# Row sums of a causal softmax: from ScalarE's accumulator to columns of ones in the product with the values

## Chip, cores and metric

One Trainium2 chip, all 8 of its cores, in one program. The metric is the device time in microseconds of the slowest core, as a median over runs. Each core computes 512 of the 4096 tokens; the cores exchange nothing.

## What is computed

```
xn  = layernorm(x)                                 # x: (4, 1024, 512), no gain or bias
q, k, v = split(xn @ Wqkv + bqkv)                  # 16 heads of 32
scores = q @ k.T / sqrt(32) - (i - j) * slope_h    # slope_h = 2**(-h/2), -inf for j > i
s   = softmax(scores) @ v  ->  @ Wo + bo
g   = silu(rmsnorm(W_down @ (silu(W_gate @ xn) * (W_up @ xn))))   # weights FP4, groups of 128
out = x + s * g                                    # 512 -> 1408 -> 512
```

## The kernel before, in words

Two cores share a batch: each takes every other tile of 128 queries (`QT` = 4 tiles) and needs all `NT` = 8 tiles of keys and values. Every f32 operand of a large product is split into two f16 parts, hi and lo, and each product is three matmuls (hi hi, hi lo, lo hi). In a split ScalarE writes hi (`unit_to_hi`, L848) and VectorE lo (`unit_to_lo`, L1012 or L1014).

The prologue, to about 50 us, normalises the tokens, turns them (`xT`) and computes the values of all heads into `vals`: for each key tile and head 32 columns hi (ScalarE, L901) and 32 columns lo (VectorE, L1085) beside each other.

Then follows a loop of 64 steps and a tail of two, a step `s` being one head `h = s // 4` and one query tile. The tiles come in the order 0, 3, 1, 2, with 256, 1024, 512 and 768 keys. All engines walk the same steps, each in an order written out by hand; an engine runs its instructions in program order and waits on semaphores:

- TensorE: scores of step s+2 (L744), transposes of the probabilities of step s-1 in units of up to 512 keys (`transposes`, L651, into the two banks `pt`), the product with the values of step s-2 (`times_values`, L764), and in between pieces of other products that a planner (`fill_plan`, by cost and due time) lays over the steps: gate and up, the down product `y` (L659), queries and keys of the next group of heads, and the turning and decoding of FP4 weights (`turn_weights`, L680). A unit can't be filled before the unit two earlier has been read (`unit_free`).
- VectorE: adds the distances to the scores and takes the row's extreme (`masked_max`, L1068), then the lo halves of step s-1, its share of the FFN items, once per head `head_out` (L1076, L1079), and bit operations on the packed weights (`decode`, L1037 to L1050).
- ScalarE: `exponent` (L874) of step s, then the hi halves of step s-1 (L848), then its reads of the FFN items (L860 to L933).
- GpSimd: lo halves of some items (L525, L533, L578), the diagonals of weight scales (`lay_scales`, L552), and `head_out` (L561 to L570), which scales a head's output and adds the bias of the values.
- SyncE's queue fetches operands and, for each head, lays queries and keys out four times (`q4`, `k4`).

The change lies in this: in the kernel before, the exponential writes the row's sum as well, through ScalarE's accumulator, into `sums`; the hardware runs that as a second instruction, ACTIVATION_READ_ACCUMULATOR, behind the exponential, with the same line number. `times_values` multiplies each block of 128 probabilities, hi and then lo, as the stationary operand with 64 columns of `vals`, hi and lo of one head, and sums over the key blocks in PSUM (`ops`, one bank, 64 columns for each query tile): 40 matmuls per head. `head_out` of VectorE, at the second step of the next head, waits for all of them, adds the hi and lo columns into `ored` and releases the bank (`o_read`), for which TensorE waits before the next head's first product (L757); then it inverts the sums (`rsum_done`). `head_out` of GpSimd multiplies the inverse by 1/P_SCALE, because the turned probabilities carry that scale and `sums` doesn't, and then the output.

Of the kernel before, what the change touches and what calls it, by code (L numbers as in the profile page):

```python
# [17 lines left out]
ALU = mybir.AluOpType  # L18
ACT = mybir.ActivationFunctionType
AX = mybir.AxisListType  # L20
F32 = mybir.dt.float32
F16 = mybir.dt.float16
# [3 lines left out]
P = 128  # L26
CORES = 8
HEADS, DH = 16, 32
# [9 lines left out]
P_SCALE = 4096.0  # L38
# [69 lines left out]
def gated_attention_ffn(nc, x, wqkv, colb_t, bv, wo, bo, gu_packed, gu_scales, dn_packed, dn_scales,  # L108
# [3 lines left out]
    NT = S // P  # L112
    QT = NT // 2
    TQ = QT * P
    GU_T = gu_packed.shape[1]
    FT = GU_T // 2
    F = FT * P
# [7 lines left out]
    TILE = [i for n in range(QT // 2) for i in (n, QT - 1 - n)]  # L125
# [12 lines left out]

    batches = [("gu", t, min(4, GU_T - t), KT) for t in range(0, GU_T, 4)]
    GU_BATCHES = len(batches)  # L140
    batches += [("dn", g, DN_T, min(4, FT - g)) for g in range(0, FT, 4)]
    scale_at = [0]
    for _, _, no, ng in batches:
        scale_at.append(scale_at[-1] + no * ng)
    first_dec = [0]
    for _, _, _, ng in batches:
        first_dec.append(first_dec[-1] + ng)
# [73 lines left out]
    def units_of(s):  # L221

        w = WIDTH[s % QT]
        return [(unit["p", s, n], (prob_base(s) + n) % 4, 4 * n, min(512, w - 512 * n) // P)
                for n in range(UNITS_OF[s % QT])]

    with ExitStack() as ctx:
        def sb(name, shape, dt):
            return ctx.enter_context(nc.sbuf_tensor(name, shape, dt))

        def sem(name):
            return ctx.enter_context(nc.semaphore(name))

        def psum(name, cols):
            return ctx.enter_context(nc.psum_tensor(name, [P, cols], F32))
# [5 lines left out]
        wo_sb = sb("wo_sb", [P, 2, KT, D], F16)  # L241
        wgu_sb = sb("wgu_sb", [P, RING, 2, KT, 4 * P], F16)
        xT = sb("xT", [P, 2, KT, S], F16)
        vals = sb("vals", [P, NT, HEADS * 2 * DH], F16)
        vals_v = vals[:, :, :].rearrange("p t (h c d) -> p t h c d", h=HEADS, c=2)

        h_region = sb("h_region", [P, KT * 3 * D], F32)
        wqkv_in = h_region[:, :].rearrange("p (k n) -> p k n", k=KT)

        assert TQ == D and FT <= 3 * KT  # L250
        HT_PLACE = sorted(range(3 * KT), key=lambda n: n % 3 != 2)
        hT = [h_region[:, n * TQ:(n + 1) * TQ].bitcast(F16).rearrange("p (c t) -> p c t", c=2)
              for n in HT_PLACE[:FT]]
# [10 lines left out]
        scores_of = [scores_sb[:, sum(WIDTH[:k]):sum(WIDTH[:k + 1])] for k in range(QT)]  # L264
        qk_nat = sb("qk_nat", [P, 2, 2, TQ + S], F16)
        q4 = sb("q4", [P, 2, TQ], F16)
        k4 = sb("k4", [P, 2, S], F16)
# [5 lines left out]

        code_region = sb("code_region", [P, GU_T * D // 8], U32)
        gu_in = code_region[:, :].rearrange("p (t w) -> p t w", t=GU_T)
        dn_in = code_region[:, 0:DN_T * F // 8].rearrange("p (t w) -> p t w", t=DN_T)
# [4 lines left out]
        ored = sb("ored", [P, QT, DH], F32)  # L281
# [7 lines left out]
        rstd = sb("rstd", [P, NT], F32)  # L289
        neghalf = sb("neghalf", [P, NT], F32)  # L290
        mn = sb("mn", [P, 4], F32)
        sums = sb("sums", [P, 2, QT], F32)
        rsum = sb("rsum", [P, QT], F32)
        rscale = sb("rscale", [P, QT], F32)
        ssq = sb("ssq", [P, QT], F32)
        rbase = sb("rbase", [P, QT], F32)
        rr = sb("rr", [P, QT], F32)
# [3 lines left out]
        shorts = psum("shorts", 512)  # L301
        slots = (shorts, longs)
        pt = [psum(f"pt{i}", 512) for i in range(2)]
        ops = psum("ops", QT * 2 * DH)
        work = [psum(f"work{i}", 512) for i in range(2)]

        out_bank = [shorts[:, :], longs[:, 0:512], longs[:, 512:1024], work[len(items) % 2][:, :]]
# [19 lines left out]
        const_done = sem("const_done")  # L327
# [20 lines left out]
        exp_done = sem("exp_done")  # L348
# [3 lines left out]
        unit_used = sem("unit_used")  # L352
        o_read = sem("o_read")
        rsum_done = sem("rsum_done")
        rscale_done = sem("rscale_done")
        o_norm = sem("o_norm")
        o_biased = sem("o_biased")

# [27 lines left out]
        out_t = out.rearrange("(t p) d -> p t d", p=P)  # L386
        xoT = xT[:, :, :, 0:TQ]
        own = xT[:, :, :, :].rearrange("p c k (n two t) -> p c k n two t", two=2, t=P)
# [30 lines left out]
        def qk_place(i):  # L419

            g, part = divmod(i, 3)
            cols = {0: slice(TQ, TQ + 512), 1: slice(0, TQ), 2: slice(TQ + 512, TQ + 1024)}[part]
            return g % 2, cols, 0 if part == 1 else 1, g
# [4 lines left out]
        def dec_dst(d):  # L428

            k = batch_of[d]  # L430
            kind, first, _, _ = batches[k]
            g = d - first_dec[k]
            return [wgu_sb[:, k % RING, c, g, 0:dec_width(d)] if kind == "gu" else wdn_sb[:, c, first + g, :]
                    for c in range(2)]
# [4 lines left out]
        def _(sp):  # L439
# [22 lines left out]
            sp.dma_start(gu_in, gu_packed.bitcast(U32)).then_inc(gu_loaded, 16)  # L462
            sp.dma_start(scales_in[:, 0:GU_T * KT], gu_scales).then_inc(scales_loaded, 16)
            sp.dma_start(scales_in[:, GU_T * KT:], dn_scales).then_inc(scales_loaded, 16)
            sp.dma_start(dist[:, :], dist_t).then_inc(dist_in, 16)
# [44 lines left out]
        def _(pool):  # L510
# [47 lines left out]
            def head_out(h):  # L558

                pool.wait_ge(rsum_done, h + 1)  # L560
                nc.gpsimd.tensor_scalar(rscale[:, :], rsum[:, :], 1.0 / P_SCALE, None,  # L561
                                        ALU.mult).then_inc(rscale_done, 1)
                pool.wait_ge(rscale_done, h + 1)
                pool.wait_ge(o_read, h + 1)
                place = xo[:, :, h * DH:(h + 1) * DH]
                nc.gpsimd.tensor_tensor(place, ored[:, :, :], rscale[:, :].unsqueeze(2).broadcast_to([P, QT, DH]),
                                        ALU.mult).then_inc(o_norm, 1)
                pool.wait_ge(o_norm, h + 1)
                pool.wait_ge(bias_done, 1)
                nc.gpsimd.tensor_tensor(place, place, bv_sb[:, h * DH:(h + 1) * DH].unsqueeze(1).broadcast_to(  # L570
                    [P, QT, DH]), ALU.add).then_inc(o_biased, 1)
# [68 lines left out]
        def _(pe):  # L640
# [112 lines left out]
            def times_values(s):  # L753
                h, n = divmod(s, QT)
                i = TILE[n]
                if n == 0 and h >= 1:
                    pe.wait_ge(o_read, h)  # L757
                dst = ops[:, i * 2 * DH:(i + 1) * 2 * DH]
                for u, place, b0, blocks in units_of(s):
                    pe.wait_ge(unit_lo, split_no[u] + 1)  # L760
                    for b in range(blocks):
                        t = b0 + b
                        for c in range(2):
                            mm = nc.tensor.matmul(dst, pt_sb[:, place, c, b * P:(b + 1) * P],  # L764
                                                  vals[:, t, h * 2 * DH:(h + 1) * 2 * DH],
                                                  start=(t == 0 and c == 0), stop=(t == 2 * i + 1 and c == 1))
                    mm.then_inc(unit_used, 1)

# [68 lines left out]
        def _(act):  # L837
# [31 lines left out]
            def exponent(s):  # L869
                h, n = divmod(s, QT)  # L870
                act.wait_ge(max_done, s + 1)
                if n == 0 and h >= 2:
                    act.wait_ge(rsum_done, h - 1)
                nc.scalar.activation(scores_of[n], scores_of[n], ACT.Exp, bias=mn[:, s % 4:s % 4 + 1], scale=-1.0,  # L874
                                     accum_out=sums[:, h % 2, TILE[n]:TILE[n] + 1]).then_inc(exp_done, 1)

            def dec_to_hi(d):

# [102 lines left out]
        def _(dve):  # L981
            def token_stats(j):
                dve.wait_ge(x_in[j], 16)
                tiles = X_LOADS[j]
                for t in tiles:
                    nc.vector.bn_stats(stats[:, t, :], x_buf[:, t, :]).then_inc(bn_done, 1)
                for t in tiles:
                    dve.wait_ge(bn_done, t + 1)
                    nc.vector.bn_aggr(mv[:, t, :], stats[:, t, :]).then_inc(mv_done, 1)
                dve.wait_ge(mv_done, tiles[-1] + 1)  # L990
                a, e = tiles[0], tiles[-1] + 1
                nc.vector.tensor_scalar(base[:, a:e], mv[:, a:e, 1], X_SCALE ** -2, LN_EPS * X_SCALE ** -2,
                                        ALU.mult, ALU.add).then_inc(base_done, 1)
# [78 lines left out]
            def head_out(h):  # L1072
                dve.wait_ge(unit_used, (h + 1) * H_UNITS)
                if h >= 1:
                    dve.wait_ge(o_norm, h)
                nc.vector.tensor_reduce(ored[:, :, :], ops[:, :].rearrange(  # L1076
                    "p (i c d) -> p i d c", i=QT, c=2), AX.X, ALU.add).then_inc(o_read, 1)
                dve.wait_ge(exp_done, (h + 1) * QT)
                nc.vector.reciprocal(rsum[:, :], sums[:, h % 2, :]).then_inc(rsum_done, 1)  # L1079

            def read(kind, i):
                bank = bank_of((kind, i))
# [48 lines left out]

            nc.vector.memset(neghalf[:, :], -0.5).then_inc(const_done, 1)
            nc.vector.memset(pt_sb[:, 0, 0, :], 0.0).then_inc(const_done, 1)
            token_stats(0)
            token_stats(1)
            normalise(0)
# [130 lines left out]
```

## Time and profile before

| | |
|---|---|
| median of 3 runs | 262.74 us (262.07 to 262.77) |
| the profiled execution's own time | 263.36 us |
| its span on the slowest core, core 3 | 261.6 us (other cores 259.3 to 261.2) |
| DMA | 17.28 MB, mean 66 GB/s, 23.1% of the engines' span on queue 1 |
| chain that ended last | PE 69%, ACT 11%, DVE 7%, issue 6%, DMA 3%, POOL 2% |

A row of the trace gives an engine, a line of the kernel, an operation, the tiles written and read, the shape of the output and of the first input, and durations. PE is TensorE, PEld its weight loads, DVE VectorE, ACT ScalarE, POOL GpSimd. PEclk is the granted clock of TensorE as a share of its full 2.4 GHz; the other level is 1.2 GHz. The span is cut from the first to the last instruction of a core; the device time holds 1.8 us more around it.

### The profile page before, as it was taken

How to read it: one execution, taken by the hardware profiler on the slowest of the kernel's cores; microseconds unless marked ns; L12 is line 12 of the kernel's file. 1: busy time of each engine (PE TensorE's matmuls, PEld its weight loads, DVE VectorE, ACT ScalarE, POOL GpSimd, SP SyncE). 2: the span in 40 equal slices, each digit the busy share in tenths (PEclk: the TensorE clock that was granted, in tenths of full speed). 3: DMA queues.
4: the chain of work that ended last, by engine and by line, in shares of the span. 5: the costliest groups of instructions: out<-in, count | busy, mean ns of one | idle time of the engine just before them, and what ended most of it. 6: DMA issues, size and time to landing. Idle time of an engine off the chain costs nothing.

```text
span 261.6 us, 5547 instructions; the slowest of 8 cores (259.3 to 261.6 us)
## 1 busy us (share of the span) xinstructions
PE 243.7 (93%) x1931; PEld 144.0 (55%) x1931; DVE 195.6 (75%) x429; ACT 180.3 (69%) x378; POOL 127.3 (49%) x157
## 2 busy tenths in 40 slices
PE   6398989999897999999999999999999999999993
PEld 2134544456564655666675666665566656666541
DVE  4476976677798898877788978787879668777335
ACT  2414257668978888976887987968787679678320
POOL 1012978816677277543153955647140240305783
PEclk9869999999999999999999999999999999999999
DMA  6998401310202010232010120202033110400004
GB/s 165 297 298 182 109 3 30 91 42 21 51 11 60 4 50 16 61 98 60 12 50 23 40 60 5 60 3 63 2 97 139 49 44 17 158 5 4 3 0 160
DMA packets 14763, 17.28 MB, mean 66 GB/s; under 512 B 3088, under 2 KB 9360, under 8 KB 14608
## 3 DMA queue, kind: packets, MB, share of 16 engines
q1 hardware_dynamic: 14736, 16.93, 23.1%
q8 instruction: 16, 0.26, 0.4%
q14 instruction: 11, 0.09, 0.2%
HBM read 9.58 MB, written 1.05 MB: 41 GB/s over the span
## 4 chain that ended last, share of the span: by engine, by line
PE 69%; ACT 11%; DVE 7%; issue 6%; DMA 3%; POOL 2%; SPq 1%; ACTq 0%; DVEq 0%; POOLq 0%
PE work L659 39%; PE pt L651 11%; PE ops L764 5%; PE longs L744 3%; DMA h_region<-in_wqkv 3%; DVE pt_sb L1014 3%; ACT scores_sb L874 3%; PE pt L680 3%; ACT pt_sb L848 2%; PE work L697 2%; PE longs L778 2%; PE shorts L744 2%; ACT x_region L887 1%; PE work L778 1%; PE shorts L778 1%
## 5 line engine op out<-in xcount | busy, mean ns | idle before, releaser
L1014 DVE SCALAR_TENSOR_TENSOR pt_sb<-pt,pt_sb 128x512 f16<-128x512 f32 (+1 forms) x96 | 54.9, 598 | 28.4 <-ACT pt_sb L848 27.9
L659 PE MATMUL work<-xT,wgu_sb 128*128 128x512 f16 x264 | 64.5, 379 | 0.3 <-POOL wgu_sb L533 0.3
L874 ACT ACTIVATE scores_sb<-scores_sb,mn 128x256 f32<-128x256 f32 (+1 forms) x64 | 52.7, 824 | 2.5 <-DVE mn L1068 2.5
L848 ACT ACTIVATE pt_sb<-pt 128x512 f16<-128x512 f32 (+1 forms) x96 | 46.3, 515 | 10.4 <-PE pt L651 10.2
L651 PE MATMUL pt<-ident,scores_sb 128*128 128x128 f32 x320 | 46.3, 274 | 1.3 <-ACT x_region L887 0.6
L651 PEld LDWEIGHTS pt<-ident,scores_sb 128*128 128x128 f32 x320 | 37.1, 141 | 13.7 <-issue 4.9
L552 POOL TENSOR_TENSOR x_region<-ident,scales_in 128x512 f16<-128x512 f16 (+2 forms) x36 | 34.5, 969 | 19.3 <-DVE code_bits L1045 13.4
L659 PE MATMUL work<-xT,wqkv_sb 128*128 128x512 f16 x144 | 35.1, 379 | 0.6 <-issue 0.6
L659 PEld LDWEIGHTS work<-xT,wgu_sb 128*128 128x128 f16 x264 | 23.6, 98 | 21.7 <-issue 0.8
L1068 DVE CUSTOM_DVE_ANT_0 scores_sb<-longs,dist 128x1024 f32<-128x1024 f32 (+1 forms) x32 | 34.4, 1075 | 0.0
L659 PE MATMUL work<-wqkv_sb,h_region 128*128 128x512 f16 x132 | 31.4, 379 | 0.0
L764 PEld LDWEIGHTS ops<-vals,pt_sb 128*128 128x128 f16 x640 | 27.4, 98 | 4.5
L764 PE MATMUL ops<-vals,pt_sb 128*128 128x64 f16 x640 | 29.1, 193 | 0.0
L578 POOL TENSOR_TENSOR h_region<-th,h_region 128x512 f16<-128x512 f32 x11 | 12.8, 1163 | 33.0 <-ACT h_region L922 33.0
L659 PE MATMUL work<-wqkv_sb,xT 128*128 128x512 f16 x84 | 19.7, 385 | 1.1 <-DVE xT L1012 1.1
L659 PEld LDWEIGHTS work<-xT,wqkv_sb 128*128 128x128 f16 x144 | 13.0, 98 | 12.9 <-issue 0.8
L525 POOL TENSOR_TENSOR qk_nat<-tf,qk_nat 128x512 f16<-128x512 f32 x12 | 14.6, 1219 | 9.7 <-ACT qk_nat L867 7.6
L659 PEld LDWEIGHTS work<-wqkv_sb,h_region 128*128 128x128 f16 x132 | 12.0, 98 | 11.6
L1068 DVE CUSTOM_DVE_ANT_0 scores_sb<-shorts,dist 128x256 f32<-128x256 f32 (+1 forms) x32 | 17.5, 548 | 0.1
L744 PE MATMUL longs<-k,q 128*128 128x512 f16 x64 | 17.4, 353 | 0.0
L533 POOL TENSOR_TENSOR wgu_sb<-x_region,wgu_sb 128x512 f16<-128x512 f32 (+1 forms) x14 | 15.4, 1098 | 3.8 <-ACT wgu_sb L890 3.8
L680 PE MATMUL pt<-x_region,code_bits 128*128 128x128 f16 x132 | 13.0, 218 | 3.7 <-DVE wgu_sb L1014 2.3
(87 smaller groups left out, 343.7 us busy)
## 6 DMA issues: line engine op xcount, KB each, us to landing
k<-qk_nat SPq DMA_DIRECT2D x64, 64.0 KB, 2.0
h_region<-in_wqkv SPq DMA_DIRECT2D x12, 256.0 KB, 8.2
q<-qk_nat SPq DMA_DIRECT2D x64, 32.0 KB, 1.9
x_region<-in_x SPq DMA_DIRECT2D x3, 512.0 KB, 9.3
x_region<-in_wo SPq DMA_DIRECT2D x1, 1024.0 KB, 5.3
x_region<-in_x SPq DMA_DIRECT2D x1, 1024.0 KB, 5.2
out<-x_region SPq DMA_DIRECT2D x4, 256.0 KB, 2.2
code_region<-in_gu_packed SPq DMA_DIRECT2D x1, 704.0 KB, 9.1
```

Of the source, the lines that this page charges most:

```text
L525: nc.gpsimd.tensor_tensor(qk_nat[:, buf, 1, cols], tf[:, i % 2, :], qk_nat[:, buf, 0, cols], ALU.subtract).then_inc(qk_lo, 1)
L533: nc.gpsimd.tensor_tensor(lo, staged[:, n % 2, 0:dec_width(d)], hi, ALU.subtract).then_inc(dec_lo, 1)
L552: nc.gpsimd.tensor_tensor(diag[k % 2][:, q * n * P:(q + 1) * n * P].rearrange("p (b e) -> p b e", b=n), ident16[:, :].unsqueeze(1).broadca ...
L651: mm = nc.tensor.transpose(pt[u % 2][:, i * P:(i + 1) * P], source(i), ident[:, :])
L659: mm = nc.tensor.matmul(dst, *terms[i], start=(i == 0), stop=(i == n - 1))
L680: mm = nc.tensor.matmul(pt[u % 2][:, b * P:(b + 1) * P], codes_of, diag[k % 2][:, block * P:(block + 1) * P], start=True, stop=True)
L744: mm = nc.tensor.matmul(slots[s % 2][:, c:e], q4[:, h % 2, i * P:(i + 1) * P], k4[:, h % 2, c:e], start=True, stop=True)
L764: mm = nc.tensor.matmul(dst, pt_sb[:, place, c, b * P:(b + 1) * P], vals[:, t, h * 2 * DH:(h + 1) * 2 * DH], start=(t == 0 and c == 0), st ...
L848: nc.scalar.activation(dst, src, ACT.Copy, scale=scale).then_inc(unit_hi, 1)
L874: nc.scalar.activation(scores_of[n], scores_of[n], ACT.Exp, bias=mn[:, s % 4:s % 4 + 1], scale=-1.0, accum_out=sums[:, h % 2, TILE[n]:TILE ...
L1014: nc.vector.scalar_tensor_tensor(out=dst, in0=src, scalar=scale, in1=hi, op0=ALU.mult, op1=ALU.subtract).then_inc(unit_lo, 1)
L1068: nc.vector.tensor_tensor_reduce(scores_of[n], slots[s % 2][:, 0:WIDTH[n]], dist[:, S - WIDTH[n]:S], -SLOPES[s // QT] / QK_SCALE ** 2, 3e3 ...
```

## The change

`vals` gets two further columns per head and key tile, which hold 1.0, filled once at the start by VectorE; a head's slice has `VW` = 66 columns, and so has a query tile's row in `ops`. Column 64 of the product is then the sum of the turned probabilities, hi and lo, over the keys, with their scale. VectorE inverts it from PSUM, ahead of the reduction. The exponential has no accumulator output and no wait for `rsum_done`; the multiplication by 1/P_SCALE on GpSimd (L561) goes, with its semaphore.

```diff
@@
+    VW = 2 * DH + 2
@@
-        vals = sb("vals", [P, NT, HEADS * 2 * DH], F16)
-        vals_v = vals[:, :, :].rearrange("p t (h c d) -> p t h c d", h=HEADS, c=2)
+        vals = sb("vals", [P, NT, HEADS, VW], F16)
+        vals_v = vals[:, :, :, 0:2 * DH].rearrange("p t h (c d) -> p t h c d", c=2)
@@
-        ops = psum("ops", QT * 2 * DH)
+        ops = psum("ops", QT * VW)
+        ops_v = ops[:, :].rearrange("p (i n) -> p i n", n=VW)
@@ GpSimd, head_out
                 pool.wait_ge(rsum_done, h + 1)
-                nc.gpsimd.tensor_scalar(rscale[:, :], rsum[:, :], 1.0 / P_SCALE, None,
-                                        ALU.mult).then_inc(rscale_done, 1)
-                pool.wait_ge(rscale_done, h + 1)
                 pool.wait_ge(o_read, h + 1)
                 place = xo[:, :, h * DH:(h + 1) * DH]
-                nc.gpsimd.tensor_tensor(place, ored[:, :, :], rscale[:, :].unsqueeze(2).broadcast_to([P, QT, DH]),
+                nc.gpsimd.tensor_tensor(place, ored[:, :, :], rsum[:, :].unsqueeze(2).broadcast_to([P, QT, DH]),
                                         ALU.mult).then_inc(o_norm, 1)
@@ TensorE, times_values
-                dst = ops[:, i * 2 * DH:(i + 1) * 2 * DH]
+                dst = ops_v[:, i, :]
@@
-                                                  vals[:, t, h * 2 * DH:(h + 1) * 2 * DH],
+                                                  vals[:, t, h, :],
@@ ScalarE, exponent
                 act.wait_ge(max_done, s + 1)
-                if n == 0 and h >= 2:
-                    act.wait_ge(rsum_done, h - 1)
-                nc.scalar.activation(scores_of[n], scores_of[n], ACT.Exp, bias=mn[:, s % 4:s % 4 + 1], scale=-1.0,
-                                     accum_out=sums[:, h % 2, TILE[n]:TILE[n] + 1]).then_inc(exp_done, 1)
+                nc.scalar.activation(scores_of[n], scores_of[n], ACT.Exp, bias=mn[:, s % 4:s % 4 + 1], scale=-1.0
+                                     ).then_inc(exp_done, 1)
@@ VectorE, head_out
-                nc.vector.tensor_reduce(ored[:, :, :], ops[:, :].rearrange(
-                    "p (i c d) -> p i d c", i=QT, c=2), AX.X, ALU.add).then_inc(o_read, 1)
-                dve.wait_ge(exp_done, (h + 1) * QT)
-                nc.vector.reciprocal(rsum[:, :], sums[:, h % 2, :]).then_inc(rsum_done, 1)
+                nc.vector.reciprocal(rsum[:, :], ops_v[:, :, 2 * DH]).then_inc(rsum_done, 1)
+                nc.vector.tensor_reduce(ored[:, :, :], ops_v[:, :, 0:2 * DH].rearrange(
+                    "p i (c d) -> p i d c", c=2), AX.X, ALU.add).then_inc(o_read, 1)
@@ VectorE, start
             nc.vector.memset(pt_sb[:, 0, 0, :], 0.0).then_inc(const_done, 1)
+            nc.vector.memset(vals[:, :, :, 2 * DH:VW], 1.0).then_inc(const_done, 1)
```

## Rows read from the trace of the kernel before

**Rows 1.** The view of the cores, the slowest one.

```profile
core 3: 261.6 us, clock 0.985
```

**Rows 2.** The page's busy time of each engine, share of the span, instructions.

```profile
PE 243.7 (93%) x1931; PEld 144.0 (55%) x1931; DVE 195.6 (75%) x429; ACT 180.3 (69%) x378; POOL 127.3 (49%) x157
```

**Rows 3.** Stretches of core 3: length, busy us of each engine, PEclk, DMA share, GB/s.

```profile
60.00:102.00 42.00, 38.61 (x345) 23.53 (x342) 36.24 (x80) 36.00 (x77) 27.37 (x32) 1.00 0.12 30
102.00:156.00 54.00, 54.00 (x476) 34.15 (x475) 43.20 (x104) 45.37 (x98) 27.44 (x36) 1.00 0.18 47
156.00:182.00 26.00, 25.16 (x232) 15.58 (x229) 21.66 (x50) 20.49 (x45) 16.84 (x23) 1.00 0.14 37
182.00:246.00 64.00, 63.79 (x572) 40.66 (x571) 47.59 (x106) 47.07 (x104) 19.70 (x32) 1.00 0.17 53
```

**Rows 4.** Timeline, TensorE, 63 to 66 us: start us, us, line, operation, count.

```profile
63.22 1.89 PE L659 MATMUL work<-xT,wqkv_sb 128*128 128x512 f16 x8
65.17 0.38 PE L680 MATMUL pt<-x_region,code_bits 128*128 128x128 f16 x4
...
65.93 0.51 PE L764 MATMUL ops<-vals,pt_sb 128*128 128x64 f16 x12
```

**Rows 5.** Groups of instructions, ScalarE: count, busy us, mean ns, idle before.

```profile
L874 ACT ACTIVATION_READ_ACCUMULATOR scores_sb<-scores_sb,mn 128x1 f32 x64 | 12.2, 190 | 0.0
```

**Rows 6.** Timeline of 163 to 169 us; in brackets the idle time before.

```profile
163.38 0.60 ACT L848 ACTIVATE wqkv_sb<-pt 128x512 f16<-128x512 f32 x1 [1.83 <-PE pt L680]
...
163.87 0.61 ACT L922 CAST h_region<-th 128x512 f16<-128x512 f32 x1
...
164.38 1.15 ACT L874 ACTIVATE scores_sb<-scores_sb,mn 128x1024 f32<-128x1024 f32 x1
...
165.43 0.19 ACT L874 ACTIVATION_READ_ACCUMULATOR scores_sb<-scores_sb,mn 128x1 f32 x1
165.52 0.37 ACT L848 ACTIVATE pt_sb<-pt 128x256 f16<-128x256 f32 x1
...
165.92 0.42 DVE L1014 SCALAR_TENSOR_TENSOR pt_sb<-pt,pt_sb 128x256 f16<-128x256 f32 x1 [0.62 <-ACT pt_sb L848]
...
166.26 0.41 DVE L1076 TENSOR_REDUCE ored<-ops 128x128 f32<-128x256 f32 x1
...
166.49 1.07 PE L651 MATMUL pt<-ident,scores_sb 128*128 128x128 f32 x8 [0.20 <-DVE pt_sb L1014]
...
168.26 0.28 PE L764 MATMUL ops<-vals,pt_sb 128*128 128x64 f16 x4
```

**Rows 7.** Timeline, ScalarE: first and last of the twelve exponentials.

```profile
63.22 0.50 ACT L874 ACTIVATE scores_sb<-scores_sb,mn 128x256 f32<-128x256 f32 x1
...
240.29 0.93 ACT L874 ACTIVATE scores_sb<-scores_sb,mn 128x768 f32<-128x768 f32 x1
```

**Rows 8.** Timeline of 79 to 82 us, all engines.

```profile
79.28 1.20 POOL L578 TENSOR_TENSOR h_region<-th,h_region 128x512 f16<-128x512 f32 x1 [1.74 <-ACT h_region L922]
79.50 1.26 DVE L1050 TENSOR_SCALAR code_bits<-code_bits 128x512 uint32<-128x512 uint32 x1
...
81.51 0.38 PE L680 MATMUL pt<-x_region,code_bits 128*128 128x128 f16 x4 [1.69 <-DVE wgu_sb L1014]
```

**Rows 9.** Groups of instructions, shapes apart: TensorE, and VectorE's part of head_out.

```profile
L764 PE MATMUL ops<-vals,pt_sb 128*128 128x64 f16 x640 | 29.1, 193 | 0.0
...
L1076 DVE TENSOR_REDUCE ored<-ops 128x128 f32<-128x256 f32 x16 | 6.7, 417 | 0.7 <-PE ops L764 0.7
...
L1079 DVE RECIPROCAL rsum<-sums 128x4 f32<-128x4 f32 x16 | 2.7, 168 | 0.0
```

**Rows 10.** Stretches, line 764 alone: PE busy (count), PEld busy, PEclk, DMA.

```profile
102.00:156.00 54.00, 8.19 (x180) 7.81 (x181) 1.00 0.18 47
...
182.00:246.00 64.00, 10.63 (x236) 10.03 (x236) 1.00 0.17 53
```

**Rows 11.** Timeline of VectorE's start.

```profile
0.88 0.27 DVE L1133 MEMSET pt_sb<- 128x256 uint32 x1
...
3.71 0.69 DVE L986 BATCH_NORM_STATS2 stats<-x_region 128x6 f32<-128x512 f32 x1 [2.56 <-DMA x_region<-in_x]
```

More of the change, by code:

```diff
@@ L291, in gated_attention_ffn @@
         mn = sb("mn", [P, 4], F32)
-        sums = sb("sums", [P, 2, QT], F32)
         rsum = sb("rsum", [P, QT], F32)
-        rscale = sb("rscale", [P, QT], F32)
         ssq = sb("ssq", [P, QT], F32)
@@ L354, in gated_attention_ffn @@
         rsum_done = sem("rsum_done")
-        rscale_done = sem("rscale_done")
         o_norm = sem("o_norm")
```

## Prediction

> **What bounds the kernel now.** I read the cores first. All eight end between 259.3 and 261.6 us and the slowest is core 3 [rows 1], the one of the page, so what holds for it holds for the chip. Then the busy shares [rows 2]: TensorE has 93% of the span, VectorE 75%, ScalarE 69%, GpSimd 49%. A share is a mean over stages, so the stretches come next [rows 3]. From 102 to 156 us TensorE is busy for the whole 54.00 us, from 182 to 246 for 63.79 of 64. Only in 60 to 102 (38.61 of 42) and in 156 to 182 (25.16 of 26) does it stand still. So two thirds of the loop over heads are bound by TensorE's instruction stream: there, anything added to that stream is paid in full, and anything taken from ScalarE is worth nothing. In the other third TensorE waits for ScalarE and VectorE.
>
> How long it waits has to be read with care, because the end of a matmul is modelled. Eight matmuls of 512 columns take 1.89 us and the last of them 0.379, so they start 216 ns apart, and an idle gap behind one is shown short by the 163 ns between. At 63.22 eight of them start; 63.22 plus eight times 0.216 is 64.95, and the next matmul starts at 65.17: a gap of 0.22 us that no idle column shows [rows 4]. Going through core 3's loop by start times in this way I count 15 gaps. The stretches show 4.45 us of idle time (3.39, 0.84, 0.21 and rounding); with 15 times 0.163 hidden behind it, the gaps are at most 6.9 us. More than that no relief of ScalarE can bring.
>
> **What the change removes.** Sixty-four accumulator reads, one behind each exponential. Their row says 12.2 us of busy time, 190 ns each [rows 5], but that isn't what they cost. At 164.38 an exponential of 1.15 us starts; the read starts at 165.43, 0.10 before the exponential's end, and the next eviction at 165.52, 0.09 behind the read. Two neighbours without a read overlap as much: the eviction at 163.38 takes 0.60 and the copy behind it starts at 163.87, 0.11 before its end [rows 6]. Without the read, then, the next instruction can start where the read starts now. The saving is 0.093 us each (I take the mean of 0.09 and 0.10, rounded down), some 6 us of ScalarE's queue in all.
>
> Of these, only those count that stand between the point where ScalarE was last idle and one of TensorE's gaps. I followed each gap back. The transposes at 166.49 waited for VectorE's low half at 165.92; that for ScalarE's eviction at 165.52; and ScalarE had no idle time since 163.38, with the exponential of 164.38 in that run [rows 6]. Doing this for all 15 gaps gives twelve exponentials, those at 63.22, 66.08, 83.62, 93.14, 96.18, 157.12, 164.38, 166.93, 176.23, 179.27, 214.18 and 240.29 [rows 6, 7]. Twelve times 0.093 is **1.1 us** gained. The widest gap, 1.69 us before 81.51, gains nothing of its own: it ends behind a shift of VectorE that takes 1.26 us and lies over a GpSimd subtraction begun at 79.28 [rows 8], and no exponential stands between that and TensorE's progress before it. Bounds: 0 us if all reads are off the path, 2.3 us if each of the twelve is worth its whole 190 ns. I take 0.093, since it is measured from start to start.
>
> The exponential's wait for the reciprocal of two heads before goes too. It is due a head and a half earlier than it is asked for, and no gap goes back to it: nothing.
>
> **What it adds on TensorE.** The 640 products with the values get 66 moving columns for 64. Twelve of them take 0.51 us, the last 193 ns, so they start 29 ns apart; 512 columns give 216. A column is then (216 - 29)/448 = 0.417 ns, and two are 0.83 ns [rows 4, 9]; the granted clock is 1.00 in all of these stretches [rows 3]. Times 640 that is 0.53 us. In the two full stretches stand 180 and 236 of the products [rows 10], 0.35 us, paid in full. The other 224 stand around gaps, which take up part of it; I take half, 0.09. Together **0.44 us** lost. Bounds: 0, if something other than columns paces products as short as these; from above the nearest wider form, 128 columns: four in 0.38 us with 0.218 for the last, 54 ns apart [rows 4], 25 ns more for each product and 16 us in all. 66 columns are far nearer to 64 than to 128, so the slope decides, and the upper side is kept as rival C.
>
> The Trainium skill (TensorE: Matmul & The Clock Gate, section Back-to-back issue gap) gives, for a stream of weight loads and matmuls, about 81 ns at 128 columns and 131 at 512. By that slope two columns are 0.26 ns and the cost 0.17 us, an estimate from that page. This trace agrees with neither figure (54 and 216 ns), so the sum keeps the trace's slope.
>
> **What it moves.** On VectorE the reciprocal (168 ns) and the reduction (417 ns) change places, and the reciprocal reads the product's bank in place of a small tile [rows 9]. Their sum stays. No row shows a reciprocal from a bank; if it took twice as long, that is 0.17 us per head on VectorE, 0.4 us on the two or three heads whose end lies ahead of a gap, and as it is four elements long I take nothing. What comes later is the end of the reduction, by 0.17 us, and TensorE waits for that before the next head's first product. The reduction begun at 166.26 ends at 166.67, and that product starts at 168.26 [rows 6]. That is the tightest of the 15 handovers, with 1.6 us to spare, so nothing; if this cover were gone, the price would be 0.17 us a head. On GpSimd a small multiplication per head goes with the wait behind it; the operations left wait for the reduction's end as before, and GpSimd, idle for half of the span, hides both. The filling of the ones is some 0.3 us of VectorE at 1.15 us, by the filling ahead of it; VectorE then waits for the first tokens until 3.71 [rows 11], and TensorE's warm-up asks only for the first two fillings. Nothing. The DMA queues are untouched.
>
> **The sum.** -1.1 + 0.44 = -0.7 us against the profiled execution's 263.36 (a span of 261.6 and 1.8 around it): 262.7. The median of the runs shown lies 0.6 lower, at 262.74, so the forecast is **262.0**. For this case alone I give 261.4 to 262.5.
>
> **Rivals.** *A: ScalarE's relief is larger.* A read may hold back the exponential's semaphore by more than 0.09 us, and an earlier eviction frees a bank for the next unit, so that gaps close in a row. With 0.19 for each of the twelve the gain is 2.3 and the time 262.74 - 2.3 + 0.44 = 260.9. For it: TensorE's transposes wait for that semaphore itself. Against: most of the gaps end at a low half on VectorE, not at an exponential. 0.15.
>
> *B: VectorE, or its overlap with GpSimd, holds the gaps.* VectorE is the busiest of the helpers in 60 to 102 us, 36.24 of 42, and the widest gap ends at such an overlap [rows 3, 8]. If ScalarE's earlier end is lost in VectorE's queue, the gain is 0 and the columns remain: 262.74 + 0.44 = 263.2. For it: the gaps around 67 us go back to VectorE's own queue. Against: the low half at 165.92, as most of those ahead of the twelve, begins after idle time put down to ScalarE [rows 6]. 0.17.
>
> *C: slower, by the operands of the product.* Each head's slice of the values now starts at a multiple of 132 bytes, not of 128, and the sums in the bank lie 264 bytes apart. If a product starts e ns later than its columns say, the loop pays e for the 416 of the full stretches and half of the others, 528. That eats the gain of 0.7 us at e = 1.4 ns, makes the kernel slower by over 0.3% from e = 2.9 ns, and gives 262.0 + 2.6 = 264.6 at 5 ns. Against: the trace's f16 products of 64, 128 and 512 columns lie on one line. For it: all of them read from round addresses, so the trace can't exclude it. 0.10.
>
> The Trainium skill (Advanced Engine Details and Errata, section Memory Cachelines) speaks for C: SBUF is read in lines of 16 bytes, and going to another line has a penalty. No row here shows a slice off such a boundary, nor what it costs.
>
> *D:* the forecast, 0.58.
>
> **How the numbers follow.** A measurement of this kernel can tell about 0.3%, 0.79 us, from no change: faster is below 261.95, slower above 263.53. The forecast's centre lies at that edge; I give 0.28 of its 0.58 to faster and 0.30 to same. A gives 0.15 to faster, B 0.17 to same, C 0.02 to same and 0.08 to slower: 0.43, 0.49, 0.08. The range reaches down to A's 260.9 and up past B's time to 263.3, which leaves out the further half of A and most of C.
>
> **What would show it.** The 64 reads are gone, and an instruction behind an exponential starts about 0.1 before its modelled end. ScalarE's busy time falls by 12 us. Twelve products with values take about 0.52 us. TensorE's idle time in 60 to 102 and 156 to 182 us falls by about 1 us in sum, with the gaps in their old places; the work of 102 to 156 takes 0.15 us more. No head's first product waits for the reduction. The prediction is wrong if the products start over 31 ns apart, if the gaps keep their width, or if one of those over 0.5 us closes.

## Result and the profile after

The change makes the kernel slightly faster: the median went from 262.91 to 261.77 us over 20 runs each, the ratio is 0.9962 with a 95% interval of 0.9948 to 0.9975, that is 1.0 us (0.7 to 1.4). The ratios and their intervals here leave out the slow runs, in which some cores showed a lower clock (five of the 20 before and three of the 20 after, at 281 to 299 us); the medians have them in. The forecast was 262.0 from 262.74.

The profiled execution took 260.92 us with a span of 259.1, which is 2.5 us shorter than before, more than the change is worth. The rest is in the main the prologue: the first score matmul came at 50.3 us on core 3 before and at 48.8 after, and between cores of one execution it varies from 48.0 to 50.3. A steadier yardstick is **the loop**, from a core's first score matmul to its last projection (1740 matmuls). It took 207.01 us before and 205.97 after (medians of the eight cores, which agree within 0.11 us). That is 1.04 less, and all loop times below are read so, from the starts in the traces.

The page of the kernel after, busy time and the chain that ended last (the numbers of the lines shown here are 4 to 6 lower than before; the reciprocal, which changed places, went from L1079 to L1070):

```profile
PE 244.0 (94%) x1931; PEld 144.9 (56%) x1931; DVE 196.2 (76%) x430; ACT 175.1 (68%) x314; POOL 123.5 (48%) x141
...
PE 82%; ACT 5%; issue 4%; DVE 3%; DMA 3%; POOL 1%; SPq 1%; ACTq 0%; DVEq 0%; POOLq 0%
```

ScalarE has 64 instructions fewer, and its share of the chain fell from 11% to 5%. Its busy time fell by 5.2 us [rows 2], though the rows of the reads had summed to 12.2 [rows 5]: the other 7.0 us of them lay over their neighbours.

The stretches of the loop on core 3, placed where the same work now stands:

```profile
58.50:100.50 42.00, 39.05 (x349) 23.94 (x346) 36.98 (x81) 35.59 (x65) 27.14 (x29) 1.00 0.11 30
100.50:153.90 53.40, 53.40 (x473) 34.10 (x472) 42.84 (x103) 43.20 (x78) 26.05 (x32) 1.00 0.17 47
153.90:179.60 25.70, 25.30 (x232) 15.78 (x231) 21.69 (x51) 19.93 (x37) 16.09 (x20) 1.00 0.16 40
179.60:243.50 63.90, 63.88 (x573) 40.95 (x572) 47.59 (x106) 45.16 (x83) 18.49 (x27) 1.00 0.17 53
```

TensorE's idle time is 2.95 + 0.40 + 0.02 = 3.37 us, where it was 3.39 + 0.84 + 0.21 = 4.44 [rows 3]. The mechanism shows in the timeline of the piece that stood in [rows 6]:

```profile
161.28 0.60 ACT L844 ACTIVATE wqkv_sb<-pt 128x512 f16<-128x512 f32 x1 [1.77 <-PE pt L676]
...
161.78 0.61 ACT L916 CAST h_region<-th 128x512 f16<-128x512 f32 x1
...
162.28 1.15 ACT L868 ACTIVATE scores_sb<-scores_sb,mn 128x1024 f32<-128x1024 f32 x1
...
163.34 0.37 ACT L844 ACTIVATE pt_sb<-pt 128x256 f16<-128x256 f32 x1
...
163.74 0.42 DVE L1008 SCALAR_TENSOR_TENSOR pt_sb<-pt,pt_sb 128x256 f16<-128x256 f32 x1 [0.53 <-ACT pt_sb L844]
...
164.08 0.17 DVE L1070 RECIPROCAL rsum<-ops 128x4 f32<-128x4 f32 x1
164.17 0.39 DVE L1071 TENSOR_REDUCE ored<-ops 128x128 f32<-128x256 f32 x1
...
164.31 1.06 PE L647 MATMUL pt<-ident,scores_sb 128*128 128x128 f32 x8
...
166.07 0.28 PE L760 MATMUL ops<-vals,pt_sb 128*128 128x66 f16 x4
```

The eviction (the hi half, L844) now starts 1.06 us behind the exponential's start, where it was 1.14, and the idle column of the transposes is empty where it had 0.20. The reduction ends at 164.17 + 0.39 = 164.56, so the handover of `ops` has 166.07 - 164.56 = 1.5 us left. The reduction starts 0.09 us behind the reciprocal, so it ends only that much later than it would have, not 0.17.

TensorE's gaps one by one on core 3, in us: the distance from one start to the next, less the usual distance behind a matmul of that width. The first line says where a gap ends in the kernel before:

```
ends at     62.71 65.17 69.45 81.51 85.77 92.23 98.34 101.54 105.06
before       0.13  0.22  0.72  1.85  0.33  0.13  0.15   0.78   0.15
after          -   0.11  0.53  1.80  0.24    -     -    0.63     -

ends at    162.95 166.49 169.09 176.90 178.35 181.44 187.68 216.33 242.58
before       0.42   0.36   0.29   0.11   0.26   0.33   0.13   0.30   0.24
after        0.30   0.26   0.19     -    0.23   0.23     -    0.19   0.14
```

A dash is less than 0.10. Not in the table are five that did not shrink: those that end at 51.27, 53.32, 67.93 and 68.27 (0.47, 0.11, 0.38 and 0.23) kept their width, and the one before 67.32 grew by 0.09, from 0.18. Two gaps of 0.15 and 0.16 opened elsewhere. All gaps over 0.10 on core 3 sum to 8.27 us before and 6.62 after. The products with the values:

```profile
L760 PE MATMUL ops<-vals,pt_sb 128*128 128x66 f16 x640 | 29.8, 193 | 0.0
```

Their busy time was 29.1 [rows 9]. Start to start inside a block the mean is 29.07 ns before and 30.24 after, within 0.04 on each core. The mean hides the shape. Of the 576 such distances on core 3, all were 28 to 30 ns before; after, 437 are still 29 or 30, and 139 are 32 to 35. So the two columns do not make each product longer by the same amount: about one in four waits 3 to 6 ns more.

### The profile page after: what moved, and what is told of

The parts are those of the page before. It is cut to its first block, busy times and chain, and to the rows that moved or that the text cites. A ratio compares the mean times of both kernels' runs of the same rounds, so it can differ in the third digit from the quotient of the medians.

```text
span 259.1 us, 5454 instructions; the slowest of 8 cores (257.5 to 259.1 us)
## 1 busy us (share of the span) xinstructions
PE 244.0 (94%) x1931; PEld 144.9 (56%) x1931; DVE 196.2 (76%) x430; ACT 175.1 (68%) x314; POOL 123.5 (48%) x141
## 4 chain that ended last, share of the span: by engine, by line
PE 82%; ACT 5%; issue 4%; DVE 3%; DMA 3%; POOL 1%; SPq 1%; ACTq 0%; DVEq 0%; POOLq 0%
PE work L655 47%; PE pt L647 14%; PE ops L760 7%; PE longs L740 4%; PE pt L676 3%; DMA h_region<-in_wqkv 3%; PE work L693 2%; PE longs L774 2%; PE shorts L740 2%; ACT pt_sb L844 1%; PE work L774 1%; PE shorts L774 1%; POOL wgu_sb L532 1%; ACT wqkv_sb L837 1%; DVE pt_sb L1008 1%
## 5 line engine op out<-in xcount | busy, mean ns | idle before, releaser
L844 ACT ACTIVATE pt_sb<-pt 128x512 f16<-128x512 f32 (+1 forms) x96 | 46.5, 517 | 13.5 <-PE pt L647 13.4
L760 PEld LDWEIGHTS ops<-vals,pt_sb 128*128 128x128 f16 x640 | 28.0, 97 | 4.5
L760 PE MATMUL ops<-vals,pt_sb 128*128 128x66 f16 x640 | 29.8, 193 | 0.0
L562 POOL TENSOR_TENSOR xo<-ored,rsum 128x128 f32<-128x128 f32 x16 | 6.7, 420 | 20.0 <-DVE ored L1071 19.9
```

The source lines that it names most:

```text
L844: nc.scalar.activation(dst, src, ACT.Copy, scale=scale).then_inc(unit_hi, 1)
```

## Experiments

Theory: the reads cost 0.09 us of ScalarE's queue each and count where a gap follows; the columns cost TensorE their own time. Rivals: the gain comes from the shorter `head_out`; the columns are free, or dear by their addresses. A ratio is to the kernel before on the same chip, with its 95% interval. None of them is 1% from 1, and several differ by less than their intervals, so the kernels are told apart by their loops, which the eight cores of each show within 0.12 us.

**The change again.**

> The whole change once more, as the yardstick of this chip. From the first score matmul to the last projection TensorE took 207.0 us before and 205.9 after in the profiles; 205.9 again, and 0.9 to 1.1 us less in time than the kernel before.

Ratio 0.9962 (0.9948 to 0.9977), loop 205.97 us. The loop's median over the cores is the same to 0.01 us as in the first profile of this kernel. It is the only kernel profiled twice, so differences under 0.1 us between others are read with care.

**The reads alone** (the kernel before; the sums are the constant 1.0, so the row sums are left out and the output is not that of the softmax):

```diff
-                nc.scalar.activation(..., scale=-1.0,
-                                     accum_out=sums[:, h % 2, TILE[n]:TILE[n] + 1]).then_inc(exp_done, 1)
+                nc.scalar.activation(..., scale=-1.0).then_inc(exp_done, 1)
+            nc.vector.memset(sums[:, :, :], 1.0).then_inc(const_done, 1)
```

> Leaves out the row sums: the kernel before without the accumulator output, the sums being a constant. Theory (the reads alone bring the gain, 0.09 us for each that stands before a gap): TensorE's loop 207.0 - 1.65 = 205.4 us, the time 1.5 to 1.7 us under before. Rival (a good part comes from head_out, a GpSimd operation less and a closer pair on VectorE): only 0.6 to 1.1 us under before, and after with its dearer columns is no slower than this one.

Ratio 0.9948 (0.9932 to 0.9963), loop 205.52 us, 1.49 less than before. The gaps sum to 6.68, close to the 6.62 of the kernel after. All of the gain is in the reads; the kernel after is 0.45 us slower than this one, so its other changes cost in sum. The rival of `head_out` falls: this kernel has `head_out` as it was.

**The columns alone** (the kernel before with `VW` = 66, the ones, and the new layout of `vals` and `ops`, the accumulator kept):

```diff
-                dst = ops[:, i * 2 * DH:(i + 1) * 2 * DH]
+                dst = ops_v[:, i, :]
-                    vals[:, t, h * 2 * DH:(h + 1) * 2 * DH],
+                    vals[:, t, h, :],
```

> The kernel before with the two columns of ones in every product with values, read by nobody; the accumulator stays. Theory (0.83 ns for each product, paid where TensorE has no gap behind it): 0.4 to 0.6 us over before. Rival (the products are not paced by columns): 0.0. Rival (slices off round addresses cost more): over 1 us. Start to start of the products 29.9 ns against 29.1 by the theory.

Ratio 1.0018 (1.0004 to 1.0032), loop 207.39, 0.38 us more. Parts and whole: -1.49 + 0.38 = -1.11 beside -1.04 measured. But the products start 30.24 ns apart and not 29.9: 1.17 ns times 640 is 0.75 us, of which half is paid and most of the rest goes into gaps that would have been there anyway (their sum fell by 0.31, from 8.27 to 7.96).

**65 columns** (the kernel after):

```diff
-                dst = ops_v[:, i, :]
+                dst = ops_v[:, i, 0:VW - 1]
-                    vals[:, t, h, :],
+                    vals[:, t, h, 0:VW - 1],
```

> The kernel after with 65 moving columns, the second column of ones not being read: that column adds nothing to the result. Theory (paced by columns): 640 x 0.42 ns = 0.27 us at most, 0.2 to 0.3 under the kernel after. Rival (a pair of f16 columns moves as one, or an odd count is dearer): no change, or slower than after.

Ratio 0.9960 (0.9947 to 0.9973), loop 205.96, products 30.24 ns apart: the same as 66, and by the same shape (29 or 30 ns, and about one in four at 32 to 35). The second column of ones costs nothing, and leaving it out brings nothing. The profile of this kernel has the same busy time:

```profile
L760 PE MATMUL ops<-vals,pt_sb 128*128 128x65 f16 x640 | 29.8, 193 | 0.0
```

**68 columns** (`VW = 2 * DH + 4` in the kernel after).

> The kernel after with four columns of ones, 68 moving columns. The products with values start 29.07 ns apart at 64 columns and 30.24 at both 65 and 66. If the step is one clock period of 1.2 GHz, 0.83 ns for each pair of columns, and a part of the 1.17 belongs to slices off round addresses, they start 31.1 apart and the loop grows by 0.3 to 0.4 us. If each further pair costs 1.17 ns, 31.4 and 0.4 to 0.5 us.

Ratio 0.9966 (0.9950 to 0.9982), loop 206.34, 0.37 more than after; 31.14 ns apart. In the mean a further pair costs 0.90 ns, near the 0.83 of the slope, and the first pair 1.17. So 0.3 ns of the first may be something else.

```profile
L760 PE MATMUL ops<-vals,pt_sb 128*128 128x68 f16 x640 | 30.3, 194 | 0.0
```

**64 columns in slices for 66** (the columns kernel above, with `0:2 * DH` read and written).

> The kernel before, reads and all, with the slices of the values at multiples of 132 bytes and the sums 264 bytes apart, but 64 moving columns as before. If a part of the 1.17 ns that 66 columns add over 64 comes from the addresses, the products start 29.3 to 29.5 ns apart and the loop is 0.1 us longer than 207.0. If it is all columns, 29.07 ns and 207.0 us, and the time is that of before.

Ratio 1.0010 (0.9991 to 1.0028), loop 207.07, 0.06 more than before, which is hardly beyond the spread of the cores; 29.37 ns apart, where slices of 64 have 29.07. So 0.30 ns come in the mean with the new addresses, and 30.24 - 29.37 = 0.87 with the pair of columns. The values and the sums both moved, but the trace can part them: where a head's slice of the values starts depends on the head, and where its sums lie depends on the query tile alone. The heads 0, 4, 8 and 12, whose slices start at a multiple of 16 bytes (4 times 132 is 528), are at 29.07 as before; the others are at 29.35 to 29.58. It is the values' address. Rival C of the prediction exists, at a tenth of the size from which it would have decided.

```profile
L766 PE MATMUL ops<-vals,pt_sb 128*128 128x64 f16 x640 | 29.2, 192 | 0.0
```

**Slices at multiples of 144 bytes** (the kernel after):

```diff
-        vals = sb("vals", [P, NT, HEADS, VW], F16)
+        vals = sb("vals", [P, NT, HEADS, 72], F16)
-                    vals[:, t, h, :],
+                    vals[:, t, h, 0:VW],
```

> The kernel after with the slices of the values at multiples of 144 bytes (a multiple of 16) in place of 132; the product still reads 66 columns. If the slices off round addresses cost anything, this is faster than after, by 0.6 us for each ns. Theory (columns alone): the same as after within 0.1 us, products 29.9 ns apart.

Ratio 0.9967 (0.9950 to 0.9984), loop 206.10, 0.13 more than after, 30.52 ns apart. Not better but slightly worse, so the expectation of a gain failed: at 66 columns a start on a multiple of 16 bytes doesn't help, though it did at 64. The traces show it head by head. Mean distance from one product's start to the next inside a block, in ns, by the head's number modulo 4, median of the eight cores; a star marks slices that start at a multiple of 16 bytes:

| columns, bytes per slice | 0 | 1 | 2 | 3 |
|---|---|---|---|---|
| 64, 128 (before) | 29.07* | 29.07* | 29.09* | 29.08* |
| 64, 132 | 29.07* | 29.49 | 29.35 | 29.58 |
| 66, 132 (after) | 30.56* | 30.09 | 30.11 | 30.28 |
| 66, 144 | 30.51* | 30.51* | 30.60* | 30.47* |
| 68, 136 | 31.35* | 30.97 | 31.30* | 30.97 |

At 64 columns the starred slices are the cheapest, at 66 and 68 the dearest. So this run is slower because all its heads now pay what heads 0, 4, 8 and 12 paid in the kernel after. It also means that the pair of columns and the address are not two costs that add: going from 64 to 66 columns in slices of 132 bytes costs 1.49 ns on the starred heads and 0.60 to 0.76 on the others, and the 0.87 is their mean. Why the order turns round isn't shown.

**Reads elsewhere** (the kernel after, an `accum_out` to a spare column on each `unit_to_hi` of the probabilities):

```diff
-                nc.scalar.activation(dst, src, ACT.Copy, scale=scale).then_inc(unit_hi, 1)
+                nc.scalar.activation(dst, src, ACT.Copy, scale=scale, accum_out=acc).then_inc(unit_hi, 1)
```

> The kernel after with an accumulator read behind each of the 96 hi halves of the probabilities, into sums that nobody uses. Theory (0.09 us of ScalarE's queue each, counted where a gap follows): the low halves wait for these evictions directly and most gaps have one or two in the run before them, so 1.2 to 3 us over after. Rival (a read costs its row's 0.19 us, or it holds back the semaphore of its own instruction by that): 3 to 6 us over after. If reads cost nothing: 0.

Ratio 1.0030 (1.0016 to 1.0044), loop 207.90, 1.93 us more than after, 0.020 for each of 96 reads; the 64 that the change removed were worth 0.023 each. Both are far under the 0.093 that a read takes from the queue, and about a tenth of the 0.19 of its row, since most reads stand where TensorE isn't waiting.

**The multiplication back on GpSimd** (the kernel after, by 1.0):

```diff
                 pool.wait_ge(rsum_done, h + 1)
+                nc.gpsimd.tensor_scalar(rscale[:, :], rsum[:, :], 1.0, None, ALU.mult).then_inc(rscale_done, 1)
+                pool.wait_ge(rscale_done, h + 1)
```

> The kernel after with a multiplication by one on GpSimd per head, where the scaling was before, and its wait. Theory (GpSimd's idle half hides it): 0.0 against after, within 0.1 us of the loop. Rival (head_out on GpSimd counts): 0.3 us or more over after.

Ratio 0.9963 (0.9939 to 0.9987), loop 205.83. It isn't slower, but 0.14 us faster: the gap of 0.15 us that ends at 144.8 in the kernel after is absent. The trace shows why. The small multiplication (0.26 us) puts off the GpSimd operation behind it, which scales the output, and the two bit operations of VectorE there take 0.42 and 0.51 us; in the kernel after they take 0.50 and 0.57. Here GpSimd's work counts by where it falls beside VectorE's bit operations, not by its length; the next three runs are about that.

**Another form of the shift.** The widest gap, 1.85 us before and 1.80 after, hardly moved. In the kernel after:

```profile
77.54 1.16 POOL L574 TENSOR_TENSOR h_region<-th,h_region 128x512 f16<-128x512 f32 x1 [2.06 <-ACT h_region L916]
77.56 1.42 DVE L1044 TENSOR_SCALAR code_bits<-code_bits 128x512 uint32<-128x512 uint32 x1
...
78.90 0.68 DVE L1008 SCALAR_TENSOR_TENSOR wgu_sb<-pt,wgu_sb 128x512 f16<-128x512 f32 x1
...
79.72 0.38 PE L676 MATMUL pt<-x_region,code_bits 128*128 128x128 f16 x4 [1.64 <-DVE wgu_sb L1008]
```

The shift takes 1.42 us where the median of its kind is 0.43. I wrote it with two tensors:

```diff
-                    nc.vector.tensor_scalar(both[:, :, 2:4, :], both[:, :, 0:2, :], 8, None,
-                                            ALU.logical_shift_right).then_inc(codes, 1)
+                    nc.vector.scalar_tensor_tensor(out=both[:, :, 2:4, :], in0=both[:, :, 0:2, :], scalar=8,
+                        in1=zeros[:, 0:no * ng, :, :], op0=ALU.logical_shift_right,
+                        op1=ALU.bitwise_or).then_inc(codes, 1)
```

> The kernel after with VectorE's shift of the packed weights (the one that takes 1.42 us at 77.56 where others take 0.43) written as an operation of two tensors, x >> 8 | 0. If the widest gap of TensorE, 1.8 us, comes from this shift waiting out a GpSimd operation that lies over it, the new form takes 0.6 to 0.9 us everywhere and the gap shrinks by 0.5 us or more; the time falls by 0.3 to 1.0 us, less what 0.3 us more per shift costs elsewhere. If the overlap is a coincidence, the gap stays or grows and the time is 0 to 1 us over after.

Ratio 1.0021 (0.9997 to 1.0045), loop 207.03, 1.06 more than after, and the gap grew to 2.07. The new form waits as the old one did:

```profile
76.97 1.16 POOL L575 TENSOR_TENSOR h_region<-th,h_region 128x512 f16<-128x512 f32 x1 [2.06 <-ACT h_region L917]
76.98 1.69 DVE L1045 SCALAR_TENSOR_TENSOR code_bits<-code_bits,zeros 128x512 uint32<-128x512 uint32 x1
```

So my premise for this run, that the form would free it, was wrong, and by what was expected of it the run speaks for a coincidence; by itself it can't part the two. The Trainium skill (SBUF — State Buffer, section Who interferes with whom) says that VectorE and GpSimd share a pair of ports, that one-input operations in a two-port mode take it and block, and that an operation with two inputs in SBUF contends with GpSimd's reads as well. By that both forms wait, as these two traces show: each ends 0.3 or 0.5 us behind the GpSimd operation's end. The trace of the kernel after shows the same at every bit operation. On core 3, 14 of them start while a GpSimd TENSOR_TENSOR is under way, and each ends 0.15 to 0.29 us behind it, whatever its own length (0.36 to 1.42 us). The two that start 8 and 27 ns ahead of one, and the three beside a GpSimd TENSOR_SCALAR, take their usual 0.28 or 0.43.

**The low half first** (both kernels): in each step of VectorE

```diff
-                if s in bits_at:
-                    decode(*bits_at[s])
                 if s in OUT_STEP:
                     out_to_lo(OUT_STEP[s])
                 if s in dec_at:
                     dec_to_lo(dec_at[s])
+                if s in bits_at:
+                    decode(*bits_at[s])
```

> The kernel after with one order changed on VectorE: in each step the low half of the decoded weights comes ahead of the bit operations on the next ones. In the kernel after TensorE's widest gaps (1.8 us before 79.72, 0.63 before 99.4, and those of 0.2 to 0.3 us at turned weights) wait for that low half, which stands behind a shift that lies over a GpSimd operation. Theory: these gaps go, TensorE's loop shortens by 1.5 to 2.8 us and the time by as much, to 259 to 260.2 us. Rival (they wait for something that is late anyway, or the diagonals on GpSimd then come late and open a gap of their own): less than 0.5 us, or slower.

> The same change of order on the kernel before. If the gaps at decoded weights and the reads are separate matters, it gains as much here as on the kernel after, 1.5 to 2.8 us in the loop, and the distance between the two kernels stays 1.0 us. If the reads only counted because VectorE's queue was in this order, the distance shrinks to 0.5 us or less.

On the kernel after: ratio 1.0034 (1.0011 to 1.0057), loop 208.29, 2.32 more. On the kernel before: 1.0087 (1.0064 to 1.0110), loop 209.10, 2.09 more. My theory of a gain fell. The two widest gaps at turned weights, 1.80 and 0.63 us, did go (one of the smaller, 0.24, grew to 0.45), and others opened at the scores, of 1.4, 1.5, 0.6 and 1.3 us. The trace of the first of the two says why:

```profile
78.29 1.16 POOL L574 TENSOR_TENSOR h_region<-th,h_region 128x512 f16<-128x512 f32 x1 [2.02 <-ACT h_region L916]
78.35 1.25 DVE L1036 TENSOR_SCALAR code_bits<-code_region 128x256 uint32<-128x256 uint32 x1
...
80.09 0.43 DVE L1044 TENSOR_SCALAR code_bits<-code_bits 128x512 uint32<-128x512 uint32 x1
80.44 0.68 DVE L1062 CUSTOM_DVE_ANT_0 scores_sb<-shorts,dist 128x512 f32<-128x512 f32 x1
...
81.27 0.27 PE L740 MATMUL shorts<-k,q 128*128 128x256 f16 x1 [1.35 <-DVE mn L1062]
```

The shift, now clear of GpSimd, takes 0.43 us; the bit operation that took its place beside the same GpSimd subtraction takes 1.25, where 0.3 is usual. That settles the cause of the widest gap: a bit operation that starts beside a GpSimd operation of two inputs waits it out, and what follows on VectorE is late, be it a low half or the masked maximum. The distance between the two kernels is 0.81 us in this order and 1.04 in the old one, so the reads are in the main a separate matter.

## Why the prediction came out as it did

- **The gain of the reads, 1.1 us forecast, is 1.49.** The mechanism and the size per read were right: eight of the gaps I had followed back shrank by 0.09 to 0.12 us, one by 0.15 and one by 0.03; one shrank by 0.19, of which 0.09 is what the gap before 67.32 had grown by, so it too gained one read. The step that failed is the count: "going through core 3's loop by start times in this way I count 15 gaps". I had left out what was about 0.15 us and less. Six gaps of 0.11 to 0.15 stood there, all closed by the change, 0.80 us together, against 0.4 that opened or grew. The same omission makes the bound of 6.9 us too low: from 60 us on, gaps down to 0.10 sum to 7.7. (The whole loop's 8.27 has two more, 0.58 us, ahead of the stretches that I read.)
- **The columns, 0.44 us forecast, are 0.38 alone and 0.45 on top of the missing reads.** The total stands on two errors that cancel, so that it came out is luck. A product costs 1.17 ns more in the mean and not 0.83, 0.75 us in all; and gaps take up half of it, not a sixth. Nor is it the slope at work as the prediction had it, two columns' time for each product: three in four keep their distance, the rest wait 3 to 6 ns more, and how long goes by the slice's address. Across the full stretch, from the gap at 101.54 to that at 162.95, the same work less the gaps grew by 0.17 us. The prediction had 0.15 for its 180 products; 208 stand there, for which the slope gives 0.17 and 1.17 ns each would give 0.24.
- **Median.** -1.49 + 0.45 = -1.04 us, against -0.7 forecast: two thirds of the gain, 262.0 for 261.77.
- **What was costed at nothing** comes to little: the parts measured alone give -1.11 us and the whole -1.04, which leaves 0.07 for all of it. The handover kept 1.5 us, and the filling of the ones took 0.27 us of VectorE at its start. GpSimd's multiplication was not nothing: taking it away cost 0.14 us. The exponential's wait was not tested alone.
- **The widest gap** lost 0.05 us, near the nothing that was forecast; its cause, the overlap, is shown. No gap over 0.5 us closed.
- **"ScalarE's busy time falls by 12 us"** was wrong: it fell by 5.2. The 12 is the sum of the rows and contradicts the prediction's own reading of their overlap, which gives 64 times 0.093, 6 us.
- **Rivals.** A (each of the twelve reads worth its whole 0.19 us, 2.3 us together) is out by the gaps, most of which shrank by 0.09 to 0.12, and by the 1.49; the reads put elsewhere don't decide it, since they give only a total. B (the gaps held by VectorE) is true of the widest gap, and the ones around 67 us (0.38 and 0.23) did not move either, but it isn't true of the others. C is real at 0.3 ns in the mean at 64 columns, and turns round at 66.

## What to carry to other kernels

An accumulator output is a second instruction whose row says twice what it takes from the queue; price it by starts, then only where the queue ends in a wait of the bounding engine. Count gaps of the bounding engine by start times and down to the smallest, since many small ones react together. Read the distances of short matmuls one by one and not only their mean: here two more columns left three products in four as they were, and the price went by the address of the slice. And moving a bit operation away from one GpSimd operation may only put another beside it.

## What the runs showed of the hardware that was not expected

- 65 and 66 moving columns give the same mean spacing, 30.24 ns; 64 give 29.37 in the same slices, and 68 give 31.14 in slices of 136 bytes. About three in four of the products of 66 stay at 29 or 30 ns and the rest take 32 to 35.
- Products of 64 columns are 29.07 ns apart where the slice of the values starts at a multiple of 16 bytes and 29.35 to 29.58 where it doesn't. Products of 66 are 30.47 to 30.60 apart where it does and 30.09 to 30.28 where it doesn't.
- A reciprocal of 4 elements read from PSUM takes 175 ns, 7 more than from SBUF, and the reduction behind it starts 0.09 us after its start.
- A bit operation on VectorE that starts while GpSimd runs an operation of two inputs ends 0.15 to 0.29 us behind that operation (0.54 in the two-tensor form of the shift): up to 1.42 us in place of 0.43, and 1.69 in place of 0.69. One that starts 8 or 27 ns ahead of it takes its usual time.
